# Twelve small inputs of a vision tower laid out as columns of its constants

## The chip, the cores and the metric

The kernel runs on one core of a Trainium2 chip. The core has TensorE (matrix products into PSUM banks), VectorE, ScalarE and GpSimd, and SyncE, which here only issues DMA transfers. Every engine works through its own list of instructions in order; semaphores order the engines among each other. Transfers are issued from the queues of SyncE (SP), ScalarE (ACT) or GpSimd (POOL); an issue takes the issuing engine's own time, the transfer itself is done by the core's 16 DMA engines. The metric is the time of one execution on the device in microseconds (us). The kernel of before took 1542.39 us, the median of three runs (1540.63 to 1543.84).

## The reference, cut to what matters

64 images of 96 x 96 x 3 are cut into 36 patches each (2304 tokens), and the tokens pass an embedding and two transformer layers of width 256, everything in float32:

```python
h = tok(x)                                   # layernorm(patch) * ln1_w -> @ W.T -> layernorm * ln2_w, + positions
h = h + attn0(layernorm(h))                  # 16 heads of 64; the softmax is mixed over the heads (reattn_w) and normed
h = h + tree(layernorm(h))                   # 8 trees of 255 nodes, depth 7: silu of the nodes on the path taken
h = h + attn1(layernorm(h))                  # 16 heads of 16, a softmax over the heads' tokens
h = h + moe(layernorm(h))                    # top 2 of 16 experts, hidden width 352, and two shared ones (704)
```

The small inputs are the biases and gains of these stages: ln1_w, ln2_w, the mixing weights and the norm's gains and offsets of the first attention, the output biases, the nodes' biases, the biases of the second attention's projection, of the shared experts and of the gate.

## The kernel before, in words

The tokens are worked on in 8 rounds of 8 images (288 tokens, as 3 tiles of 96 rows, or as 288 columns). For each engine a written order lists the steps of a round (PE_ORDER, ACT_ORDER, DVE_ORDER, POOL_ORDER, SP_ORDER); a mark `>` moves a step one round ahead, `<` one round behind, so that steps of up to three rounds lie side by side. Behind the rounds the 51 tiles of the experts run through a loop of their own.

Steps of the first round that matter here, in their order:

- `sums` on TensorE (line 826): the products of ln1_w with the embedding's weights; `scale` on VectorE (lines 1092 to 1096) makes the scaled weights.
- `embed0`, `embed1` (line 784): 24 matmuls, the embedding; ScalarE copies the two banks out (line 622), then `turne` transposes them (line 791).
- `patch` on VectorE: statistics of the patches (lines 1161 to 1166), and in the first round `setup` behind them: it splits the experts' biases into three bfloat16 parts (lines 1103 and 1105), waits for the small inputs, and makes from them what the later steps need (lines 1108 to 1119), the step counter `made` ending at SETUP.
- `ln2`, `ln3`, `ln4` on VectorE with GpSimd's roots between them (lines 1126, 582, 584, 1181, 1185, 1132): the embedding's layer norm, positions, and the first layer norm of the tower.
- `xA` (line 798): the transposes back, with 18 idle products ahead of them in the first round (line 766, 36 matmul records), which only keep TensorE busy. ScalarE copies the result out, having waited for `made` in the first round.
- `qk0` to `qk7` (line 862): 64 matmuls of the first attention's projection. qk0 waits in the first round for `qkv_in`, which counts both w_qkv and att_sums.
- S, T, U, M, R, N, V, W for each of four pairs of images: scores, softmax, mixing over the heads, the norm, values and the weighted sum. N (line 1243) writes the normed attention into the tile `att`, in which the row of sums and the zeros were put once by the transfer of att_sums (101 rows of 1152 floats).

SP's queue holds, in this order: the constants, w_tok, the first patches transposed and plain, w_qkv, att_sums, the nine other weights (w_out0, w_tree, w_leaf, w_in1, w_out1, w_sh1, w_sh3, w_sh2, w_gate), and behind a wait for the split the scratch writes. ScalarE's queue holds g_ln1, b_e and the twelve inputs of the list `small` ahead of ScalarE's first computation. `const` is one tile of 128 rows and 1282 columns of float32; C(name) gives a group of its columns.

Of the kernel before, what the change touches and what calls it, by code (L numbers as in the profile page):

```python
# [23 lines left out]
BF16 = mybir.dt.bfloat16  # L24
# [47 lines left out]
SPLIT = SCALED + 5  # L72
SETUP = SPLIT + 10
CLEARED = 2
# [5 lines left out]
def layout(parts):  # L80

    at, out = 0, {}
    for name, width in parts:
# [6 lines left out]
                   ("head4", 4), ("right", 2), ("below", TT), ("below16", E_), ("iota", E_),  # L90
                   ("pos", NT * D), ("minushalf", L), ("start", 1), ("third", 1), ("token", 2 * NT)])


def constants():

    c = np.zeros((128, CW), np.float32)

    def put(name, a):
        at, w = COLS[name]
        c[:a.shape[0], at:at + w] = a  # L100

    r = np.arange(128)
    put("ident", np.eye(128))
    put("ones", np.ones((128, 128)))
    pair = np.zeros((128, PT))
    for m in range(2):
        pair[m * SLOT + np.arange(L), m * L + np.arange(L)] = 1
    put("pair", pair)
    put("query", r[:, None] // H == np.arange(IG))
    put("head4", (r[:, None] % 64) // 16 == np.arange(4))  # L110
    put("below", r[:, None] < np.arange(TT))
    put("below16", r[:, None] < np.arange(E_))
    put("iota", np.tile(np.arange(E_), (128, 1)))
    put("minushalf", np.full((128, L), -0.5))
    put("start", 128 * r[:, None])
    put("third", r[:, None] // 3)
    put("token", np.tile(r[:, None] + TT * np.arange(NT) - TB, (1, 2)))

    toward = np.zeros((128, NODES), np.float32)
    rights = np.full((128, 2), 99.0)  # L120
    for node in range(NODES - 1):
        n, k = node, 0
        while n:
            up = (n - 1) // 2
            toward[up, node] = 1 if n == 2 * up + 2 else -1
            k += n == 2 * up + 2
            n = up
        rights[node % 128, node // 128] = k
    put("right", rights)
    w = np.float32(1) / np.float32(10000.0) ** (np.arange(D // 4, dtype=np.float32) / np.float32(D // 4 - 1))  # L130
    y, x = np.meshgrid(np.arange(6, dtype=np.float32), np.arange(6, dtype=np.float32), indexing="ij")
    y, x = y.reshape(-1)[:, None] * w, x.reshape(-1)[:, None] * w
    pos = np.concatenate([np.sin(x), np.cos(x), np.sin(y), np.cos(y)], 1)
    put("pos", np.tile(pos, (IB, 1)).reshape(NT, TT, D).transpose(1, 0, 2).reshape(TT, NT * D))
    empty = np.zeros((SLOT_ROWS, 2), np.float32)
    empty.view(np.int32)[:, 0] = T + np.arange(SLOT_ROWS) % 128
    return c, toward, empty

# [71 lines left out]
def phase1(nc, dram, out_dram, bank, we, we_in, load, const, C, queue, bias_parts, semaphore):  # L210
    slots, token_x = queue.slots, queue.token_x
    ctx = ExitStack()
    with ctx:  # L213
# [15 lines left out]
        def columns(parts, start, n):  # L229
# [40 lines left out]
        w_gate = sb("w_gate", [128, DC, E_])  # L270
        b_gate = sb("b_gate", [TT, E_])
        g_ln1 = sb("g_ln1", [128, KP])
        g_ln2 = sb("g_ln2", [TT, D])
        g_head = sb("g_head", [VR, H])
        b_out0 = sb("b_out0", [128, DC])
        b_tree = sb("b_tree", [128, FC])
        b_tree2 = sb("b_tree2", [128, FC])
        b_in1 = sb("b_in1", [128, 6])
        b_k1 = sb("b_k1", [128, DC, 4])
        b_q1 = sb("b_q1", [128, DC])  # L280
        b_out1 = sb("b_out1", [128, DC])
        b_sh1 = sb("b_sh1", [128, SC])
        b_sh12 = sb("b_sh12", [128, SC])
        b_sh3 = sb("b_sh3", [128, SC])
        b_sh2 = sb("b_sh2", [128, DC])
        toward = sb("toward", [128, NODES], BF16)
        wx = sb("wx", [128, H])
        wm = sb("wm", [128, 2])
# [23 lines left out]
        zb = sb("zb", [128, 2, TB])  # L312
        toward32 = th[:, :, :].rearrange("p a t -> p (a t)")[:, 0:NODES]
        dec = sb("dec", [128, TB], BF16)
# [39 lines left out]
        parts_out = semaphore("parts_out")  # L354
        small_in = semaphore("small_in")
        gain_in = semaphore("gain_in")
        cleared = semaphore("cleared")
# [95 lines left out]
        first = [(const[:, :], dram["const"]), (w_tok[:, :, :], dram["w_tok"])]  # L453
        small = [
            (wx[:, :], dram["wx"]), (toward32, dram["toward"]),
            (b_tree[:, :], dram["b_tree"]), (b_sh1[:, :], dram["b_sh1"]), (b_in1[:, :], dram["b_in1"]),
            (g_ln2[:, :], dram["g_ln2"].partition_broadcast(TT)), (g_head[:, :], dram["g_head"]),
            (b_out0[:, :], dram["b_out0"]), (b_out1[:, :], dram["b_out1"]),
            (b_sh3[:, :], dram["b_sh3"]), (b_sh2[:, :], dram["b_sh2"]), (b_gate[:, :], dram["b_gate"].partition_broadcast(TT)),
        ]  # L460
        rest = [
# [43 lines left out]
        def _(sp):  # L505
# [4 lines left out]
            def steps(s, r):  # L510
# [19 lines left out]
                if s == "load":  # L530
                    if r:

                        sp.wait_ge(sc_done.sem, sc_done.at(r - 1, PAIRS))
                    if r == 0:
                        for dst, src in first:
                            sp.dma_start(dst, src).then_inc(first_in, 16)
                    sp.dma_start(patchT, dram["patches_t"][bass.ds(r * 128, 128), :, :]).then_inc(patchT_in.sem, 16)
                    sp.dma_start(patch, dram["patches"][bass.ds(r * TT, TT), :, :]).then_inc(patch_in.sem, 16)
                    if r == 0:
                        sp.dma_start(w_qkv[:, :, :], dram["w_qkv"]).then_inc(qkv_in, 16)  # L540
                        sp.dma_start(att[:, :, :, :].rearrange("q g m i -> q (g m i)"), dram["att_sums"]).then_inc(qkv_in, 16)
                        for dst, src in rest:
                            sp.dma_start(dst, src).then_inc(rest_in, 16)
                        sp.wait_ge(made, SPLIT)
                        sp.dma_start(bias_parts, parts.rearrange("e k n -> e (k n)")).then_inc(parts_out, 16)
                        sp.dma_start(slots, dram["empty"]).then_inc(emptied, 16)
                        sp.dma_start(token_x[T:T + 128, :], dram["zeros"]).then_inc(emptied, 16)
                        sp.dma_start(out_dram[T:T + 128, :], dram["zeros"]).then_inc(emptied, 16)
# [71 lines left out]
        def _(act):  # L620
            def copy(dst, src, sem, **kw):
                nc.scalar.activation(dst, src, ACT.Identity, **kw).then_inc(sem.sem, 1)  # L622

            act.dma_start(g_ln1[:, :], dram["g_ln1"]).then_inc(gain_in, 16)
            act.dma_start(b32, dram["b_e"]).then_inc(b_in, 16)
            for dst, src in small:
                act.dma_start(dst, src).then_inc(small_in, 16)

# [132 lines left out]
        def _(pe):  # L761
# [59 lines left out]
            def sums():  # L821

                pe.wait_ge(gain_in, 16)
                pe.wait_ge(made, BANKS)
                for k in range(KP):
                    last = nc.tensor.matmul(bank[2][:, 0:D], g_ln1[:, k:k + 1].to_broadcast([128, 128]), w_tok[:, k, :],
                                            start=k == 0, stop=k == KP - 1)
                last.then_inc(summed, 1)

            def steps(s, r):  # L830
# [21 lines left out]
                if s[:2] == "qk":  # L852
                    if s == "qk0":
                        pe.wait_ge(xTA_ready.sem, xTA_ready.at(r, 2))
                        freed(hM_ready, r - 1, NT)
                        if r == 0:
                            pe.wait_ge(qkv_in, 32)
                    for c in range(2 * int(s[2:]), 2 * int(s[2:]) + 2):
# [214 lines left out]
        def _(dve):  # L1073
# [13 lines left out]
            def scale():  # L1087

                dve.wait_ge(gain_in, 16)
                dve.wait_ge(first_in, 16 * len(first))  # L1090
# [8 lines left out]
            def setup():  # L1099
# [6 lines left out]
                assert n[0] == SPLIT  # L1106
                dve.wait_ge(small_in, 16 * len(small))
                step(v.tensor_reduce(wm[:, 0:1], wx[:, :], X, ALU.add, negate=True))
# [8 lines left out]
                step(v.tensor_scalar(b_q1[:, :], b_in1[:, 0:2], 0.25, None, ALU.mult))  # L1117
                step(v.tensor_copy(toward[:, :], toward32))
                v.tensor_copy(token[:, :, :], C("token", TT).rearrange("p (e j) -> p e j", e=2)).then_inc(made, 1)
# [33 lines left out]
            def steps(s, r):  # L1153
# [82 lines left out]
                if s[0] == "N":  # L1236

                    dve.wait_ge(mix_rstd.sem, mix_rstd.at(r, 2 * p + 2))
                    if p:
                        dve.wait_ge(av_done.sem, av_done.at(r, 2 * p))  # L1240
                    for m in range(2):
                        q = slice(SLOT * m, SLOT * m + L)
                        v.tensor_tensor(att[q, :, m, :], mix[q, p % 2, :, :],  # L1243
                                        var[q, 2, :].unsqueeze(1).to_broadcast([L, H, L]), ALU.mult).then_inc(att_ready.sem, 1)
# [490 lines left out]
```

## Time and profile before

| | before |
|---|---|
| median of three runs | 1542.39 us |
| the profiled execution, its own time | 1543.84 us |
| its span, first to last instruction | 1542.0 us |
| TensorE busy | 1416.3 us, 92% of the span |
| VectorE busy | 734.9 us, 48% |
| ScalarE busy | 574.6 us, 37% |
| GpSimd busy | 431.5 us, 28% |
| mean granted clock of TensorE | 0.966 |
| moved by DMA | 66.63 MB, 43 GB/s on the mean |

The busy times are sums over the whole span. The granted clock is 1.00 at 2.4 GHz and 0.50 at 1.2 GHz. The profile tells for each idle time of an engine what ended it; a wait for many transfers is put down to the one that landed last.

### The profile page before, as it was taken

How to read it: one execution, taken by the hardware profiler on the slowest of the kernel's cores; microseconds unless marked ns; L12 is line 12 of the kernel's file. 1: busy time of each engine (PE TensorE's matmuls, PEld its weight loads, DVE VectorE, ACT ScalarE, POOL GpSimd, SP SyncE). 2: the span in 40 equal slices, each digit the busy share in tenths (PEclk: the TensorE clock that was granted, in tenths of full speed). 3: DMA queues.
4: the chain of work that ended last, by engine and by line, in shares of the span. 5: the costliest groups of instructions: out<-in, count | busy, mean ns of one | idle time of the engine just before them, and what ended most of it. 6: DMA issues, size and time to landing. Idle time of an engine off the chain costs nothing. (4 is left out here: it accounts for less than half of the span.)

```text
span 1542.0 us, 28323 instructions
## 1 busy us (share of the span) xinstructions
PE 1416.3 (92%) x10917; PEld 1006.2 (65%) x10917; DVE 734.9 (48%) x2010; ACT 574.6 (37%) x1221; POOL 431.5 (28%) x300
## 2 busy tenths in 40 slices
PE   3289889999999999999999999999889889999996
PEld 2266657766776777677667767766666656666664
DVE  3115365566566556656656565665444441222221
ACT  0033352455246245524634452463233223333332
POOL 0006042023303412340332234033100124554543
PEclk7689989999999999999999999999999999999998
DMA  8301010001001000100100010000008223333332
GB/s 288 136 1 47 1 47 1 2 9 55 1 10 55 1 2 9 55 1 10 33 23 1 9 55 1 10 9 1 2 9 326 89 86 49 54 50 56 49 56 31
DMA packets 31630, 66.63 MB, mean 43 GB/s; under 512 B 13031, under 2 KB 24439, under 8 KB 28124
## 3 DMA queue, kind: packets, MB, share of 16 engines
q1 hardware_dynamic: 18374, 51.09, 9.9%
q0 software_dynamic: 11328, 13.42, 5.5%
q8 instruction: 90, 1.47, 0.4%
q10 hardware_dynamic: 1798, 0.32, 0.1%
q14 instruction: 40, 0.33, 0.1%
HBM read 53.30 MB, written 12.11 MB: 42 GB/s over the span
## 5 line engine op out<-in xcount | busy, mean ns | idle before, releaser
L622 ACT ACTIVATE we<-bank 128x288 f32<-128x288 f32 (+3 forms) x352 | 165.5, 513 | 250.0 <-PE bank L862 91.0
L596 POOL TENSOR_TENSOR var<-var,const 100x36 f32<-100x36 f32 x32 | 202.1, 6314 | 60.0 <-DVE we L1243 58.6
L784 PE MATMUL bank<-xTB,we 128*128 128x288 f32 x704 | 199.8, 420 | 11.8 <-DVE big L1292 7.3
L784 PEld LDWEIGHTS bank<-xTB,we 128*128 128x128 f32 x704 | 128.4, 194 | 61.8 <-issue 20.2
L1570 PE MATMUL bank<-we,big 128*128 x408 | 148.0, 485 | 0.0
L862 PE MATMUL bank<-we 128*128 128x288 f32 x512 | 134.1, 414 | 1.7 <-ACT we L622 1.7
L784 PE MATMUL bank<-big,we 128*128 128x288 f32 x512 | 125.5, 406 | 0.0
L874 PE MATMUL bank<-we 128*101 128x512 f32 x256 | 120.7, 601 | 0.3
L784 PE MATMUL bank<-we 128*128 128x288 f32 x448 | 115.1, 413 | 4.5 <-DVE load L1096 3.9
L1272 DVE SCALAR_TENSOR_TENSOR big<-bank,const,zb 128x288 f32<-128x288 f32 x128 | 66.2, 518 | 102.0 <-PE bank L818 98.9
L1532 POOL DMA_INDIRECT out<-w_out,slot x51 | 81.0, 1587 | 119.6 <-ACT w_out L1648 109.7
L784 PEld LDWEIGHTS bank<-big,we 128*128 128x128 f32 x512 | 96.7, 190 | 26.0
L862 PEld LDWEIGHTS bank<-we 128*128 128x128 f32 x512 | 95.8, 192 | 26.8 <-ACT we L622 2.1
L784 PE MATMUL bank<-xTB,w_sh 128*128 128x288 f32 (+1 forms) x384 | 108.8, 431 | 2.2 <-ACT zb L622 1.4
L570 POOL TENSOR_SCALAR rsB<-mvB 96x3 f32<-96x3 f32 x16 | 3.1, 194 | 381.1 <-DVE mvB L1129 381.1
L591 POOL TENSOR_SCALAR var<-var 100x36 f32<-100x36 f32 x32 | 7.6, 238 | 361.1 <-DVE var L1235 361.1
L784 PEld LDWEIGHTS bank<-we 128*128 128x128 f32 x448 | 86.6, 194 | 32.4 <-issue 4.7
L1660 DVE SCALAR_TENSOR_TENSOR big<-big,bank 128x352 f32<-128x352 f32 x51 | 26.6, 522 | 157.3 <-ACT big L1636 157.3
L622 ACT ACTIVATE zb<-bank,b_tree 128x288 f32<-128x288 f32 x128 | 63.5, 496 | 96.7 <-PE bank L784 69.7
L1570 PEld LDWEIGHTS bank<-we,big 128*128 128x128 f32 x408 | 69.1, 189 | 37.9 <-issue 16.3
L784 PEld LDWEIGHTS bank<-xTB,w_sh 128*128 128x128 f32 (+1 forms) x384 | 66.5, 187 | 31.1 <-DVE big L1332 7.5
L1592 PE MATMUL bank<-we,big 128*128 (+1 forms) x306 | 74.7, 380 | 0.7 <-ACT big L1629 0.7
(175 smaller groups left out, 2182.6 us busy)
## 6 DMA issues: line engine op xcount, KB each, us to landing
we<-in_we SPq DMA_DIRECT2D x1, 11968.0 KB, 33.0
we<-in_patches_t SPq DMA_DIRECT2D x8, 864.0 KB, 5.4
we<-in_patches SPq DMA_DIRECT2D x8, 864.0 KB, 8.1
we<-in_we SPq DMA_DIRECT2D x1, 3264.0 KB, 13.3
we<-in_w_qkv SPq DMA_DIRECT2D x1, 3072.0 KB
token_x<-xg SPq DMA_DIRECT2D x8, 288.0 KB, 2.9
out<-big SPq DMA_DIRECT2D x8, 288.0 KB, 2.9
we<-in_we SPq DMA_DIRECT2D x1, 2176.0 KB, 12.5
```

Source lines behind the costliest of these rows:

```text
L570: nc.gpsimd.tensor_scalar(mid, var_ap, 1.0, eps, ALU.mult, ALU.add).then_inc(done.sem, 1)
L591: nc.gpsimd.tensor_scalar(var[:, 1, :], var[:, 0, :], 1.0 / H, 1e-3, ALU.mult, ALU.add).then_inc(mix_rstd.sem, 1)
L596: nc.gpsimd.tensor_tensor(var[:, 2, :], var[:, 1, :], minus[0:SP2, 0:L], ALU.pow).then_inc(mix_rstd.sem, 1)
L622: nc.scalar.activation(dst, src, ACT.Identity, **kw).then_inc(sem.sem, 1)
L784: last = nc.tensor.matmul(dst, weight[0:n, k, cols], x[0:n, k, :], start=k == 0, stop=k == chunks - 1)
L862: last = nc.tensor.matmul(bank[c % 2][:, 0:TB], w_qkv[:, k, c * 128:(c + 1) * 128], images[:, k, :, 0:L], start=k == 0, stop=k == DC - 1)
L874: last = nc.tensor.matmul(bank[n][0:VR, :], xTA[:, k, 2 * SLOT * p:2 * SLOT * p + VR], w_qkv[:, k, 2 * INNER + 512 * n:2 * INNER + 512 * ( ...
L1272: v.scalar_tensor_tensor(big[:, e, :], bank[7][:, 0:TB], C("right")[:, e % 2:e % 2 + 1], zb[:, e % 2, :], ALU.is_equal, ALU.mult).then_inc ...
L1532: nc.gpsimd.indirect_dma_start(out=out_dram, out_offset=bass.IndirectOffsetOnAxis(ap=slot[:, x.s, 0:1].bitcast(I32), axis=0), in_=yx[:, x. ...
L1570: last = nc.tensor.matmul(dst, xgT[:, x.k, m, :], weight(e, 128, a + m * INTER, INTER), start=False, stop=m == DC - 1)
L1592: last = nc.tensor.matmul(y_bank[x.b], axT[0:part[c], x.k, c, :], weight(e, part[c], W2 + c * D, D), start=c == 0, stop=c == IC - 1)
L1660: v.scalar_tensor_tensor(ax[:, x.b, 0:INTER], ax[:, x.b, 0:INTER], 1.0, z1_bank[x.b], ALU.add, ALU.mult).then_inc(silu_done, 1)
```

## The change

All inputs of the list `small`, and g_ln1 with them, become columns of the array of constants, which grows from 1282 to 1760 columns; there were twelve in the list and g_ln1 was a transfer of its own. g_ln2 and b_gate, which a transfer had spread over 96 rows, are tiled on the host; att's companion g_head is placed in 101 of the rows. `toward`, which was sent as 256 columns of float32 and cast to bfloat16 on VectorE, is sent as bfloat16 pairs in 128 columns, and the cast goes (SETUP is one less). The semaphores small_in and gain_in and their waits go. The transfer of att_sums stays and gets a semaphore of its own, sums_in; qk0 waits for w_qkv alone, and VectorE waits for sums_in ahead of N0 in the first round.

```diff
-                   ("pos", NT * D), ("minushalf", L), ("start", 1), ("third", 1), ("token", 2 * NT)])
+                   ("pos", NT * D), ("minushalf", L), ("start", 1), ("third", 1), ("token", 2 * NT),
+                   ("wx", H), ("b_tree", FC), ("b_sh1", SC), ("b_in1", 6), ("g_head", H), ("b_out0", DC), ("b_out1", DC),
+                   ("b_sh3", SC), ("b_sh2", DC), ("g_ln1", KP), ("b_gate", E_), ("g_ln2", D), ("toward", NODES // 2)])
...
+    for name, a in given.items():
+        put(name, a)
+    put("toward", (toward.view(np.uint32) >> 16).astype(np.uint16).view(np.float32))
...
-        b_gate = sb("b_gate", [TT, E_])
-        g_ln1 = sb("g_ln1", [128, KP])
-        g_ln2 = sb("g_ln2", [TT, D])
-        g_head = sb("g_head", [VR, H])
+        b_gate = C("b_gate", TT)
+        g_ln1 = C("g_ln1")
+        g_ln2 = C("g_ln2", TT)
+        g_head = C("g_head", VR)
...
-        toward = sb("toward", [128, NODES], BF16)
-        wx = sb("wx", [128, H])
+        toward = C("toward").bitcast(BF16)
+        wx = C("wx")
...
-        small = [
-            (wx[:, :], dram["wx"]), (toward32, dram["toward"]),
-            (b_tree[:, :], dram["b_tree"]), (b_sh1[:, :], dram["b_sh1"]), (b_in1[:, :], dram["b_in1"]),
-            (g_ln2[:, :], dram["g_ln2"].partition_broadcast(TT)), (g_head[:, :], dram["g_head"]),
-            (b_out0[:, :], dram["b_out0"]), (b_out1[:, :], dram["b_out1"]),
-            (b_sh3[:, :], dram["b_sh3"]), (b_sh2[:, :], dram["b_sh2"]), (b_gate[:, :], dram["b_gate"].partition_broadcast(TT)),
-        ]
...
-                        sp.dma_start(att[:, :, :, :].rearrange("q g m i -> q (g m i)"), dram["att_sums"]).then_inc(qkv_in, 16)
+                        sp.dma_start(att[:, :, :, :].rearrange("q g m i -> q (g m i)"), dram["att_sums"]).then_inc(sums_in, 16)
...
-            act.dma_start(g_ln1[:, :], dram["g_ln1"]).then_inc(gain_in, 16)
             act.dma_start(b32, dram["b_e"]).then_inc(b_in, 16)
-            for dst, src in small:
-                act.dma_start(dst, src).then_inc(small_in, 16)
...
-                pe.wait_ge(gain_in, 16)
...
-                            pe.wait_ge(qkv_in, 32)
+                            pe.wait_ge(qkv_in, 16)
...
-                dve.wait_ge(gain_in, 16)
...
-                dve.wait_ge(small_in, 16 * len(small))
...
-                step(v.tensor_copy(toward[:, :], toward32))
...
+                    if r == 0 and p == 0:
+                        dve.wait_ge(sums_in, 16)
```

## Rows read from the trace of the kernel before

**Rows 1.** Busy time by stretch: stretch, us, busy (x count) of PE, PEld, DVE, ACT, POOL; clock, DMA share, GB/s.
```profile
472.00:644.00 172.00, 169.48 (x1466) 121.69 (x1465) 105.63 (x283) 80.81 (x168) 57.26 (x29) 1.00 0.09 27
```
**Rows 2.** Waits of 0 to 80 us: us in total, times, longest.
```profile
DVE wm L1108 <- DMA b_gate<-in_b_gate: 45.2, 1, 45.2
ACT L622 <- issue: 42.2, 1, 42.2
...
PE bank L826 <- DMA we<-in_w_tok: 7.8, 1, 7.8
```
**Rows 3.** Timeline of 0 to 75 us: start, duration, engine, line, operation, count, idle before.
```profile
3.88 21.78 SPq L543 DMA_DIRECT2D we<-in_w_out  x1
...
5.34 26.81 ACTq L627 DMA_DIRECT2D b_out<-in_b_out  x2
...
16.16 8.64 PE L784 MATMUL bank<-we 128*128 128x288 f32 x24 [3.88 <-DVE load L1096]
...
22.52 0.51 DVE L1103 CAST big<-hB 16x704 bf16<-16x704 f32 x1
...
38.91 7.85 SPq L543 DMA_DIRECT2D w_gate<-in_w_gate  x1
42.16 1.28 ACT L622 ACT_TABLE_LOAD   x1 [42.16 <-issue]
...
45.53 9.48 PE L766 MATMUL bank<-const 128*128 128x256 f32 x36
...
68.27 0.17 DVE L1108 TENSOR_REDUCE wm<-wx 128x1 f32<-128x16 f32 x1 [45.24 <-DMA b_gate<-in_b_gate]
...
70.94 1.09 DVE L1126 BATCH_NORM_STATS2 stA<-bank 96x6 f32<-96x256 f32 x3
```
**Rows 4.** Timeline of 70 to 135 us.
```profile
80.67 1.19 PE L798 MATMUL bank<-const,we 96*128 96x96 f32 x6 [25.65 <-DVE we L1132]
...
82.73 17.49 PE L862 MATMUL bank<-we 128*128 128x288 f32 x64 [0.87 <-ACT we L622]
...
121.08 0.34 SPq L537 DMA_DIRECT2D we<-in_patches_t  x1
...
123.45 1.53 DVE L1243 TENSOR_TENSOR we<-we,var 36x576 f32<-36x576 f32 x2
```
**Rows 5.** DMA: queues in 60 to 68 us; w_gate's issue (KB, us to landing).
```profile
q1 hardware_dynamic: 43, 0.20, 6.1%
q10 hardware_dynamic: 42, 0.00, 0.3%
...
w_gate<-in_w_gate SPq DMA_DIRECT2D x1, 16.0 KB, 30.6
```
**Rows 6.** DMA in 0 to 8 us, ScalarE's queue q10 there, and 22 to 24 us.
```profile
DMA packets 708, 2.12 MB, mean 264 GB/s; under 512 B 329, under 2 KB 350, under 8 KB 708
...
q10 hardware_dynamic: 334, 0.08, 4.4%
...
DMA packets 45, 0.05 MB, mean 26 GB/s; under 512 B 29, under 2 KB 35, under 8 KB 45
```
**Rows 7.** Timeline of 135 to 215 us, the same steps in the next round.
```profile
151.78 0.41 ACT L622 ACTIVATE we<-bank 128x288 f32<-128x288 f32 x1 [6.24 <-PE bank L784]
...
152.25 0.86 PE L791 MATMUL bank<-const,we 128*96 128x128 f32 x6 [0.50 <-ACT we L622]
...
165.87 0.66 PE L798 MATMUL bank<-const,we 96*128 96x96 f32 x6
...
167.34 15.79 PE L862 MATMUL bank<-we 128*128 128x288 f32 x64 [0.80 <-ACT we L622]
```
**Rows 8.** Stretches of 1 us, TensorE alone: busy, granted clock, DMA share, GB/s.
```profile
86.00:87.00 1.00, 1.00 (x5) 0.90 0.00 0
...
103.00:104.00 1.00, 1.00 (x7) 0.64 0.00 0
```
**Rows 9.** VectorE's groups by line: count, busy us, mean ns, idle before.
```profile
L1181 DVE SCALAR_TENSOR_TENSOR we<-bank,mvA,g_ln 96x256 f32<-96x256 f32 x24 | 10.1, 473 | 22.7 <-POOL rsA L584 22.7
L1185 DVE SCALAR_TENSOR_TENSOR we<-we,rsA,const 96x256 f32<-96x256 f32 x24 | 10.1, 472 | 0.0
```

More of the change, by code:

```diff
@@ L72 @@
 SPLIT = SCALED + 5
-SETUP = SPLIT + 10
+SETUP = SPLIT + 9
 CLEARED = 2
@@ L90, with constants @@
                    ("head4", 4), ("right", 2), ("below", TT), ("below16", E_), ("iota", E_),
-                   ("pos", NT * D), ("minushalf", L), ("start", 1), ("third", 1), ("token", 2 * NT)])
-def constants():
+                   ("pos", NT * D), ("minushalf", L), ("start", 1), ("third", 1), ("token", 2 * NT),
+                   ("wx", H), ("b_tree", FC), ("b_sh1", SC), ("b_in1", 6), ("g_head", H), ("b_out0", DC), ("b_out1", DC),
+                   ("b_sh3", SC), ("b_sh2", DC), ("g_ln1", KP), ("b_gate", E_), ("g_ln2", D), ("toward", NODES // 2)])
+def constants(given):
     c = np.zeros((128, CW), np.float32)
@@ L136, in constants @@
     empty.view(np.int32)[:, 0] = T + np.arange(SLOT_ROWS) % 128
-    return c, toward, empty
+    return c, empty
 def program(nc, dram, out_dram):
@@ L270, in phase1 @@
         w_gate = sb("w_gate", [128, DC, E_])
-        b_gate = sb("b_gate", [TT, E_])
-        g_ln1 = sb("g_ln1", [128, KP])
-        g_ln2 = sb("g_ln2", [TT, D])
-        g_head = sb("g_head", [VR, H])
-        b_out0 = sb("b_out0", [128, DC])
-        b_tree = sb("b_tree", [128, FC])
+        b_gate = C("b_gate", TT)
+        g_ln1 = C("g_ln1")
+        g_ln2 = C("g_ln2", TT)
+        g_head = C("g_head", VR)
+        b_out0 = C("b_out0")
+        b_tree = C("b_tree")
         b_tree2 = sb("b_tree2", [128, FC])
-        b_in1 = sb("b_in1", [128, 6])
+        b_in1 = C("b_in1")
         b_k1 = sb("b_k1", [128, DC, 4])
         b_q1 = sb("b_q1", [128, DC])
-        b_out1 = sb("b_out1", [128, DC])
-        b_sh1 = sb("b_sh1", [128, SC])
+        b_out1 = C("b_out1")
+        b_sh1 = C("b_sh1")
         b_sh12 = sb("b_sh12", [128, SC])
-        b_sh3 = sb("b_sh3", [128, SC])
-        b_sh2 = sb("b_sh2", [128, DC])
-        toward = sb("toward", [128, NODES], BF16)
-        wx = sb("wx", [128, H])
+        b_sh3 = C("b_sh3")
+        b_sh2 = C("b_sh2")
+        toward = C("toward").bitcast(BF16)
+        wx = C("wx")
         wm = sb("wm", [128, 2])
@@ L312, in phase1 @@
         zb = sb("zb", [128, 2, TB])
-        toward32 = th[:, :, :].rearrange("p a t -> p (a t)")[:, 0:NODES]
         dec = sb("dec", [128, TB], BF16)
@@ L354, in phase1 @@
         parts_out = semaphore("parts_out")
-        small_in = semaphore("small_in")
-        gain_in = semaphore("gain_in")
+        sums_in = semaphore("sums_in")
         cleared = semaphore("cleared")
@@ L1685, in column @@
         return out.reshape(chunks, 128).T
-    const, toward, empty = constants()
     f = np.float32
@@ L1708 @@
     sums[L, :, 0] = sums[SLOT + L, :, 1] = 1
+    const, empty = constants({
+        "wx": np.tile(a["L0_attn_reattn_w"], (IG, 1)), "b_tree": column(tree_b.reshape(-1), FC), "b_sh1": column(a["L1_ffn_sb1"], SC),
+        "b_in1": column(in1_b, 6), "g_head": np.concatenate([g, b[:1], np.zeros((SLOT - L - 1, H), f), g, b[:1]]),
+        "b_out0": column(a["L0_attn_b_out"], DC), "b_out1": column(a["L1_attn_b_out"], DC), "b_sh3": column(a["L1_ffn_sb3"], SC),
+        "b_sh2": column(a["L1_ffn_sb2"], DC), "g_ln1": column(a["L0_tok_ln1_w"], KP),
+        "b_gate": np.tile(a["L1_ffn_gate_b"], (TT, 1)), "g_ln2": np.tile(a["L0_tok_ln2_w"], (TT, 1)),
+    })
@@ L1709 @@
     arrays = {
-        "const": const, "toward": toward,
+        "const": const,
         "patches_t": a["x"].reshape(NB, IB, 3, 6, 16, 6, 16).transpose(0, 2, 4, 6, 1, 3, 5).reshape(NB, KP, 128, TB).transpose(0, 2, 1, 3).reshape(NB * 128, KP, TB),
         "patches": a["x"].reshape(B, 3, 6, 16, 6, 16).transpose(0, 2, 4, 1, 3, 5).reshape(NB, NT, TT, PD).transpose(0, 2, 1, 3).reshape(NB * TT, NT, PD),
-        "w_tok": rows(a["L0_tok_W"].T), "g_ln1": column(a["L0_tok_ln1_w"], KP), "g_ln2": a["L0_tok_ln2_w"],
@@ L1714 @@
-        "w_qkv": rows(a["L0_attn_w_qkv"]), "w_out0": rows(a["L0_attn_w_out"]), "b_out0": column(a["L0_attn_b_out"], DC),
-        "g_head": np.concatenate([g, b[:1], np.zeros((SLOT - L - 1, H), f), g, b[:1]]), "att_sums": sums.reshape(VR, -1),
-        "wx": np.tile(a["L0_attn_reattn_w"], (IG, 1)),
-        "w_tree": rows(tree.reshape(-1, D).T), "b_tree": column(tree_b.reshape(-1), FC),
+        "w_tok": rows(a["L0_tok_W"].T),
+        "w_qkv": rows(a["L0_attn_w_qkv"]), "w_out0": rows(a["L0_attn_w_out"]),
@@ L1718 @@
+        "att_sums": sums.reshape(VR, -1),
+        "w_tree": rows(tree.reshape(-1, D).T),
         "w_leaf": rows(leaf.reshape(D, -1).T),
-        "w_in1": rows(in1.T), "b_in1": column(in1_b, 6), "w_out1": rows(a["L1_attn_w_out"].T), "b_out1": column(a["L1_attn_b_out"], DC),
+        "w_in1": rows(in1.T), "w_out1": rows(a["L1_attn_w_out"].T),
         "w_sh1": rows(a["L1_ffn_sw1"]), "w_sh3": rows(a["L1_ffn_sw3"]), "w_sh2": rows(sh2),
-        "b_sh1": column(a["L1_ffn_sb1"], SC), "b_sh3": column(a["L1_ffn_sb3"], SC), "b_sh2": column(a["L1_ffn_sb2"], DC),
@@ L1722 @@
-        "w_gate": rows(a["L1_ffn_gate_w"]), "b_gate": a["L1_ffn_gate_b"],
+        "w_gate": rows(a["L1_ffn_gate_w"]),
         "we": we, "b_e": np.concatenate([a["L1_ffn_b1"], a["L1_ffn_b3"]], 1), "empty": empty, "zeros": np.zeros((128, D), f),
```

## The prediction

> **What bounds the kernel now.** I read the busy times by stretch first. In the middle of the kernel TensorE works 169.48 of 172 us [rows 1], so little is to be had there by waiting less. The start is different: the waits of the first 80 us [rows 2] show VectorE idle 45.2 us until the transfer of b_gate has landed, and ScalarE doing nothing for 42.2 us. The timeline of the first 75 us [rows 3] puts them in order. ScalarE's queue issues its small transfers, and the issue of the two b_out takes 26.81 us; SP's issue of w_out0 takes 21.78 us. So ScalarE, whose first work is to copy the embedding out of PSUM, is stuck in its issues until 42. TensorE has finished the embedding at 16.16 + 8.64 = 24.80. VectorE ends its last work of line 1103 at 22.52 + 0.51 = 23.03 and then waits for all twelve small transfers until 68.27. It has eleven short operations of setup to do, and the layer norm of the embedding (I call its start ln2) follows at 70.94. TensorE gets its first real work after that at 80.67 (line 798) and starts the qkv product, qk0, at 82.73 [rows 4]. This is one path: from 7.8 (TensorE's first matmul, released by w_tok, rows 2) to 24.80 it is work, from there to 68.27 it is waiting, and everything later hangs on it.
>
> Why did the small transfers take until 68? In the stretch 60 to 68 us [rows 5] SP's queue has 43 packets of 0.20 MB and a share of 6.1% of 16 engines. One engine of 16 is 6.25%, so a single DMA engine is still working, at 25 GB/s (0.20 MB in 8 us), and 42 small packets of ScalarE's queue pass beside its 43 large ones, one to one. att_sums, 101 rows of 1152 floats, is 465 KB, and 18.6 us at that rate. Of the same height is g_head on ScalarE's queue, also of 101 rows, and both blocked issues of rows 3 come right behind these two in their queues. The change removes the transfer of g_head and keeps that of att_sums. The Trainium skill has a rule for it (DMA: Bandwidth & Descriptors, section "Why a DMA increments its semaphore by 16 and not by 1"): a transfer is spread over the largest number of engines up to 16 that divides its outer count, and for the prime 101 that is one. By that rule, the trace agrees with its 6.1%.
>
> **The change, part by part.** The sum is made against the profiled execution: span 1542.0 us, own time 1543.84, the highest of the three, whose median is 1542.39. The difference is then taken from the median.
>
> *Front, up to the embedding.* The constants grow by 478 columns of 128 x 4 bytes, 245 KB. The first 8 us move 264 GB/s on the mean, start-up included [rows 6]; at that rate this is 0.93 us, and since w_tok is queued behind the constants, TensorE's first matmul can move by as much. Against it goes what ScalarE's queue no longer sends: its packets had 4.4% of the engines in these 8 us [rows 6], 0.35 us. So the front lies between a gain of 0.35 and a loss of 0.93; I take a loss of 0.4, nearer to the bytes than to the packets. The total doesn't grow to speak of (toward and g_ln2 were 224 KB themselves), so the patches, behind w_tok, land about as before.
>
> *ScalarE's copies.* With one issue left (b_e) ScalarE is free after about 2 us, and its table load (1.28 us in rows 3) has 20 us of room. In the next round the copy begins 0.47 us before the transposes of line 791, which take 0.86 us at full clock [rows 7]. New: the embedding ends at 24.80 + 0.4 = 25.20, copy 0.47, transposes 0.86: ln2 begins at 26.53.
>
> *VectorE's setup.* It no longer waits, so it begins at 23.03 + 0.4 = 23.43 and takes 70.94 - 68.27 = 2.67 us, or less, as the cast of toward goes. It ends by 26.1, 0.4 us ahead of ln2, hidden behind ScalarE's copy and the transposes. Were the patches to land later than the 0.4 us counted, it would show, one for one. ln2 moves from 70.94 to 26.53, by 44.4 us.
>
> *From ln2 to qk0.* 80.67 - 70.94 = 9.73 us of VectorE and GpSimd stay: 36.26. TensorE's 36 idle products of line 766 (9.48 us in rows 3) follow the transposes of line 791, from 26.53 to 36.01 at the latest, and end in time by 0.2 us; if they took longer, it would cost that much. The transposes of line 798 with what follows up to qk0 took 82.73 - 80.67 = 2.06 us after 20 us of idleness, and 167.34 - 165.87 = 1.47 in the next round [rows 4, 7]: 0.6 gained. qk0 starts at 37.7, 45.0 us earlier.
>
> *TensorE's clock.* Before, qk0 began at the low clock, 1.2 GHz, which rose within 86 to 87 us [rows 8]; the product took 17.49 us against 15.79 in the next round [rows 4, 7]. After the change TensorE has worked until about 36 and should start at 2.4 GHz. But short idle times cost the clock elsewhere: within 103 to 104 us it falls [rows 8], 3 us behind the end of the dense product of line 862 at 100.2 and although TensorE works again. Between the transposes of 165.87 and the product of 167.34 it holds. The gap here is of the same size. So the gain lies between 0 and 1.7; I take the middle, 0.9.
>
> *The new wait at N0.* It stands on VectorE ahead of line 1243. Behind it are N0's two multiplications, the following softmax steps on VectorE's queue, and through att_ready the first product W0 of TensorE. It is reached at 123.45 [rows 4] - 45.9 = 77.5. att_sums is queued ahead of w_out0 and all others on SP's queue, and the last of these, w_gate, landed at 38.91 + 30.6 = 69.5 [rows 3, 5]. So the wait costs nothing, with 8 us to spare at the least. SP's next loads were issued at 121.08 and come at about 75.2, again behind that drain; they meet free engines.
>
> *qk0 waits for w_qkv alone.* In 22 to 24 us all 45 packets are under 8 KB [rows 6]; w_qkv has rows of 24 KB for a partition and so was in by 22. qk0 wants it at 37.7: 15 us to spare.
>
> *The rest.* The columns of the constants are read in all rounds. Line 1181 reads g_ln2 from its own tile, line 1185 reads pos from the constants, at the same shape: 473 and 472 ns [rows 9]. The place costs nothing. From qk0 on the work keeps its distances and moves as a block.
>
> Sum: 44.4 + 0.6 + 0.9 = 45.9 us. Own time 1497.9, median 1542.39 - 45.9 = 1496.5.
>
> **The rivals.**
>
> *The single engine still holds qk0 (3%).* If the wait for w_qkv ended only with the drain of 69.5, qk0 would start at about 70, 12.7 us earlier than before: 1529.7. For it: one engine is that late. Against it: w_qkv is queued ahead of att_sums, and its large packets had ended by 22.
>
> *The sums come too late for N0 (4%).* If the one engine serves att_sums slower than before, the new wait takes the place of the old one. Up to 77.5 this is free; landing at 82 it would cost 4.5, 1501. For it: the transfer keeps its shape, and the engine has 18.6 us of it. Against it: the drain of all that is queued ended 8 us sooner. The skill's rule of the one engine (same page and section) speaks for this rival, as the change leaves the 101 rows as they are; by it too the time is 18.6 us at the rate of rows 5, and the sum stays.
>
> *ScalarE is freed only in part (3%).* If not its list of issues but the load on the DMA engines kept it (b_e or the table load late like the rest), the copies would still begin at 42.16 + 1.28 = 43.4. VectorE's wait would be gone, and ln2 would begin at about 43.4 + 0.8 + 0.9 = 45.1 instead of 70.94: 25.8 gained, 1516.6. For it: the table load stands at 42 in rows 3. Against it: it stands right behind the last issue, and the long issue is the one behind g_head.
>
> *Slower than before (1%).* Operands in the wide constants are slower to read. In the rounds there are 128 path products, 64 + 24 + 48 + 8 reads on VectorE and 64 biases on ScalarE: 336 operations. If each were on the path and cost x more, the 45.9 us would be gone at x = 137 ns, and from 146 ns on the kernel would be measurably slower; at 200 ns it would be at 1542.4 - 45.9 + 67.2 = 1563.7. Rows 9 stand against it with 1 ns between the two places.
>
> That the change does less than it says is in the first and third of these: the twelve transfers are surely gone, only what they hid can differ.
>
> **How the numbers follow.** Forecast 89%, the others 3, 4, 3 and 1%. The forecast's own ends: front -0.35 to 0.93 around 0.4, clock 0 to 1.7 around 0.9, and 3.2 us between the three runs of before; to that I add an estimated 1 us each way, since falls of the clock like that at 103 us cost about 1.7 us apiece (the same half clock for the same 3 us as ahead of 86) and may come or stay away in a moved program. Together some 4 us to either side, and upward on to 1502.5 to take in most of the late sums: 1491.5 to 1502.5. A measurement tells 0.2%, 3.1 us, from no change: faster 98%, same 1%, slower 1%.
>
> **What would show it.** VectorE's setup should begin at 23 to 24 us with no wait for a DMA; ScalarE's two copies lie between 20 and 26 us; the transposes of line 791 begin at about 25.7, ln2 at 26 to 27, qk0 at 37 to 39 us, taking 15.8 us if the clock held and up to 17.5 if not. N0 shows no wait for att_sums. The tail of one engine is still there, to about 70 us, now beside running work. From qk0 to the end the distances are those of before within 2 us. A first matmul later than 8.8 us, or TensorE idle before qk0 with a DMA as its releaser, would show me wrong.

## The result

| | before | after |
|---|---|---|
| median of the runs taken together | 1541.51 us (4 runs, 1533.42 to 1543.84) | 1496.76 us (4 runs, 1493.1 to 1498.75) |
| profiled execution: own time, span | 1543.84, 1542.0 us | 1493.1, 1491.3 us |
| mean granted clock of TensorE | 0.966 | 0.983 |

The ratio is 0.9714, with a 95% interval of 0.969 to 0.9738: the kernel has become faster by 2.9%, 44.8 us by the medians. The forecast was 1496.5. The two profiled executions lie further apart than that, 50.7 us by their spans; where the 6 us between the two numbers come from is part of what follows.

The timeline of the first 45 us of the changed kernel, with the columns of [rows 3] (the lines have moved: 777, 784, 759, 791 and 854 are the embedding, its transposes, the idle products, xA's transposes and the first product of the attention):

```profile
1.15 1.28 ACT L618 ACT_TABLE_LOAD   x1 [1.15 <-PEq L1720]
...
4.22 19.61 SPq L539 DMA_DIRECT2D we<-in_w_out  x1
...
7.52 4.85 PE L818 MATMUL bank<-we,const 128*128 128x256 f32 x12 [7.52 <-DMA we<-in_w_tok]
...
16.25 8.82 PE L777 MATMUL bank<-we 128*128 128x288 f32 x24 [3.89 <-DVE load L1087]
...
23.16 0.17 DVE L1098 TENSOR_REDUCE wm<-const 128x1 f32<-128x16 f32 x1
...
25.11 0.41 ACT L618 ACTIVATE we<-bank 128x288 f32<-128x288 f32 x1 [2.50 <-PE bank L777]
...
25.57 0.86 PE L784 MATMUL bank<-const,we 128*96 128x128 f32 x6 [0.50 <-ACT we L618]
...
26.27 7.94 PE L759 MATMUL bank<-const 128*128 128x256 f32 x36
26.53 1.09 DVE L1115 BATCH_NORM_STATS2 stA<-bank 96x6 f32<-96x256 f32 x3 [1.07 <-PE bank L784]
...
36.25 0.69 PE L791 MATMUL bank<-const,we 96*128 96x96 f32 x6 [2.04 <-DVE we L1121]
...
37.80 7.53 PE L854 MATMUL bank<-we 128*128 128x288 f32 x23 [0.87 <-ACT we L618]
```

ScalarE has its table at 2.4 us and copies as soon as TensorE is done; VectorE's setup starts at 23.16 with no idle time in its row, where [rows 3] had 45.24 us for b_gate. ln2 stands at 26.53 and qk0 at 37.80, against 70.94 and 82.73. SP's issue of w_out0 is still blocked, for 19.61 us. At N0 nothing waits (same view, 45 to 130 us), and SP's next loads go out ahead of it:

```profile
74.80 0.34 SPq L533 DMA_DIRECT2D we<-in_patches_t  x1
...
77.15 1.53 DVE L1234 TENSOR_TENSOR we<-we,var 36x576 f32<-36x576 f32 x2
```

The DMA queues of the changed kernel, over the whole span (packets, MB, share of 16 engines), with the issue of w_qkv (KB, us to landing), and then 22 to 24 us:

```profile
q1 hardware_dynamic: 18374, 51.34, 10.2%
...
q10 hardware_dynamic: 32, 0.05, 0.0%
...
we<-in_w_qkv SPq DMA_DIRECT2D x1, 3072.0 KB, 17.5
...
q1 hardware_dynamic: 11, 0.05, 6.3%
```

ScalarE's queue, with 334 packets in the first 8 us alone before [rows 6], has 32 in all. w_qkv lands at 3.27 + 17.5 = 20.8. Between 22 and 24 us a single engine of sixteen works (6.3%), at 25 GB/s: that is att_sums, eleven packets in 2 us, while fifteen engines have nothing to do because SP can't get the next issue out.

The reads from the constants in the rounds, VectorE's groups by line, the two places of [rows 9]:

```profile
L1170 DVE SCALAR_TENSOR_TENSOR we<-bank,mvA,const 96x256 f32<-96x256 f32 x24 | 10.1, 474 | 22.3 <-POOL rsA L580 22.3
L1174 DVE SCALAR_TENSOR_TENSOR we<-we,rsA,const 96x256 f32<-96x256 f32 x24 | 10.1, 473 | 0.0
```

### The profile page after: what moved, and what is told of

Read it like the earlier page. It is cut to its first block and busy times, and to the rows that moved or that the text cites. A ratio compares the mean times of both kernels' runs of the same rounds, so it can differ in the third digit from the quotient of the medians.

```text
span 1491.3 us, 28308 instructions
## 1 busy us (share of the span) xinstructions
PE 1409.1 (94%) x10917; PEld 1002.0 (67%) x10917; DVE 735.1 (49%) x2009; ACT 574.0 (38%) x1221; POOL 431.8 (29%) x300
## 5 line engine op out<-in xcount | busy, mean ns | idle before, releaser
L1651 DVE SCALAR_TENSOR_TENSOR big<-big,bank 128x352 f32<-128x352 f32 x51 | 26.6, 522 | 157.3 <-ACT big L1627 157.3
L777 PEld LDWEIGHTS bank<-xTB,w_sh 128*128 128x128 f32 (+1 forms) x384 | 65.7, 185 | 30.6 <-DVE big L1323 7.8
## 6 DMA issues: line engine op xcount, KB each, us to landing
we<-in_we SPq DMA_DIRECT2D x1, 11968.0 KB, 33.2
we<-in_w_qkv SPq DMA_DIRECT2D x1, 3072.0 KB, 17.5
```

The lines of the kernel that those rows point to most:

```text
L777: last = nc.tensor.matmul(dst, weight[0:n, k, cols], x[0:n, k, :], start=k == 0, stop=k == chunks - 1)
L1651: v.scalar_tensor_tensor(ax[:, x.b, 0:INTER], ax[:, x.b, 0:INTER], 1.0, z1_bank[x.b], ALU.add, ALU.mult).then_inc(silu_done, 1)
```

## The experiments

The theory: the gain is the pair of waits at the start, of which the later one counts. ScalarE was held by its blocked issues, VectorE by the landing of the small transfers, and att_sums on one engine would hold qk0 next if the two transfers still shared a semaphore. Ten kernels were run on the chip, each beside the kernel before; the ratios are to that kernel.

### The second part undone, and the second part alone

The changed kernel with one line more:

```diff
                             pe.wait_ge(qkv_in, 16)
+                            pe.wait_ge(sums_in, 16)
```

> The changed kernel with the second part undone: qk0 waits again for w_qkv and att_sums both. Theory (att_sums is served by one engine in the order of SP's queue, directly behind that engine's share of w_qkv): the sixteenth engine has 18.6 us of it from about 20 us on, so it lands at 39 to 41 and qk0, which the changed kernel starts at 37.8, starts at 39.5 to 41.5; 1496.8 + 1.5 to 3.5, say 1499. Rival 1 (the transfer is served last, up to the drain of the engine at 68 to 70): qk0 at 68 to 70, 1528. Rival 2 (the separate semaphore is worth nothing): qk0 at 37.8, 1497.

Measured: 1508.82 us, ratio 0.9795 (0.9766 to 0.9825). In its timeline qk0 starts with the landing of att_sums as its releaser:

```profile
48.17 17.94 PE L855 MATMUL bank<-we 128*128 128x288 f32 x64 [11.15 <-DMA we<-in_att_sums]
```

So the separate semaphore is worth 48.17 - 37.80 = 10.4 us inside the changed kernel. Neither of my times was met: both rivals fall, and of the theory the order holds (the transfer is served in its place and not last) but not its size, as it lands at 48.2 and not at 39 to 41. The DMA view of this kernel for 30 to 34 us tells why:

```profile
DMA packets 104, 1.39 MB, mean 347 GB/s; under 512 B 10, under 2 KB 10, under 8 KB 23
```

The transfers that run beside it then have packets of 16 KB; those between 2 and 8 KB are att_sums': 23 - 10 = 13 in 4 us, 3.3 to the microsecond. Between 22 and 24 us, with the other engines idle, it was 5.5. My 18.6 us used the rate of the lone engine for all of it. The two rates account for the landing: some 22 packets by 24 us, and the other 79 at 3.3 to the microsecond take 24 us more.

The other way round, the kernel before with the second part alone (sums_in for att_sums, waited for at N0):

> The kernel before with the second part alone: att_sums on its own semaphore, waited for at N0; the small transfers stay on ScalarE's queue. Theory: qk0 starts at 82.7 because of ScalarE and VectorE, 40 us after both transfers have landed, so nothing changes: 1541.5, within 3 us of the kernel before, ln2 at 70.9. Rival (the part gives its own share of the gain): 1525 or less.

Measured: 1541.75, ratio 1.0009 (0.9992 to 1.0026); ln2 at 70.11. If att_sums lands here as in the kernel above, at 48.2, qk0 comes over 30 us after it. The part is worth nothing alone and 10.4 us beside the first.

### ScalarE freed alone, and the wait removed alone

The kernel before, the small transfers moved from ScalarE's queue to the end of SP's weights:

```diff
                             sp.dma_start(dst, src).then_inc(rest_in, 16)
+                        for dst, src in small:
+                            sp.dma_start(dst, src).then_inc(small_in, 16)
...
-            for dst, src in small:
-                act.dma_start(dst, src).then_inc(small_in, 16)
```

> The kernel before with the twelve small transfers issued from SP's queue behind the nine weights, and no longer from ScalarE's: ScalarE is free early, but VectorE's setup still waits for all twelve. Theory (the wait of the setup is the later of the two, ScalarE's issues are hidden behind it): the embedding is copied at 22 to 26 us, but the setup starts at 70 to 75, when the one engine has drained, now with the small packets at the end of its ring; ln2 at 73 to 78, 1541.5 + 2 to 7, say 1546. Rival (ScalarE's blocked issues were the loss): ln2 near 27, 1497.

Measured: 1544.78, ratio 1.0045 (1.0026 to 1.0064), slightly slower. From its timeline:

```profile
1.63 1.28 ACT L624 ACT_TABLE_LOAD   x1 [1.63 <-PEq L1725]
...
25.20 0.86 PE L791 MATMUL bank<-const,we 128*96 128x128 f32 x6 [0.50 <-ACT we L624]
...
73.09 0.17 DVE L1108 TENSOR_REDUCE wm<-wx 128x1 f32<-128x16 f32 x1 [49.04 <-DMA b_gate<-in_b_gate]
```

ScalarE is free at 3 us and the embedding is transposed at 25.2, as in the changed kernel (25.57); nothing of it reaches the end, since the setup waits until 73.09. The transfers were moved, not taken out, and land 4.8 us later than before, which is about what the kernel lost.

And the changed kernel with the twelve transfers put back on ScalarE's queue, into space that nobody reads before the first tree step (this kernel sends more than it needs, nothing is left out):

```diff
             act.dma_start(b32, dram["b_e"]).then_inc(b_in, 16)
+            for dst, src in small:
+                act.dma_start(dst, src).then_inc(small_in, 16)
```

> The changed kernel with the twelve small transfers put back on ScalarE's queue, into space that nobody reads until the first tree step; the setup uses the columns of the constants and waits for none of them. Theory (ScalarE's issues stall behind g_head's 101 rows until about 42 us, and only then does it copy the embedding): copies at 43.5, ln2 at 45 to 46, qk0 at 56 to 57; the gain left is 26 of 44.8 us: 1516. Rival 1 (ScalarE's stall cost nothing, only the wait for the small transfers did): 1497. Rival 2 (the load on the DMA engines delays ScalarE whoever issues): would have shown in the changed kernel already.

Measured: 1507.67, ratio 0.9797 (0.9775 to 0.982).

```profile
5.09 23.44 ACTq L632 DMA_DIRECT2D th<-in_old_b_out  x2
...
33.19 1.28 ACT L628 ACT_TABLE_LOAD   x1 [33.19 <-issue]
...
36.86 1.09 DVE L1129 BATCH_NORM_STATS2 stA<-bank 96x6 f32<-96x256 f32 x3 [10.12 <-PE bank L798]
...
48.14 15.79 PE L868 MATMUL bank<-we 128*128 128x288 f32 x64 [0.87 <-ACT we L628]
```

The stall behind g_head is there again, 23.44 us, and ScalarE's issues cost the path 48.14 - 37.80 = 10.3 us. That is less than the 18 to 19 us expected: ScalarE is free at 33.2 and not at 42, since the last two issues did not block this time (b_gate 0.53 us; [rows 3] end ScalarE's issues at 42.16). This list is one transfer shorter than that of before (g_ln1 stays a column); whether that is why its last issues don't block was not tested.

Together: of the 44.9 us at qk0, the landing of the small transfers is what the path had to lose first; with it gone, ScalarE's issues are worth 10.3 and the shared semaphore of qk0 10.4, and neither gives anything while the setup still waits for that landing. The 10.3 is for issues that end at 33.2; what issues up to 42, as before, would cost was not measured.

### The 101 rows

The kernel before, g_head alone sent as 96 and 5 rows:

```diff
-            (g_head[:, :], dram["g_head"]),
+            (g_head[0:TT, :], dram["g_head"][0:TT, :]), (g_head[TT:VR, :], dram["g_head"][TT:VR, :]),
```

> The kernel before with g_head alone sent as two transfers, 96 and 5 rows; all else as before. Theory (ScalarE's long issue is the queue of one DMA engine filled by g_head's 101 packets; the rest of the small packets pass one to one beside SP's packets, and on the one engine that are att_sums' 101): the issues of the small transfers no longer block for long, ScalarE copies the embedding at 22 to 26 us, and the small transfers land at 34 to 40, ln2 at 37 to 43 and qk0 at 48 to 54: 1539 - 29 to 35, say 1507. Rival 1 (the load of the DMA engines, not the 101 rows, blocks ScalarE and delays the small transfers): within 3 us of the kernel before, 1539. Rival 2 (g_head was all of it): as fast as the changed kernel, 1495.

Measured: 1513.37, ratio 0.9821 (0.9785 to 0.9857).

```profile
5.91 0.83 ACTq L627 DMA_DIRECT2D b_out<-in_b_out  x2
...
10.68 8.35 ACTq L627 DMA_DIRECT2D b_gate<-in_b_gate  x1
...
41.69 0.17 DVE L1108 TENSOR_REDUCE wm<-wx 128x1 f32<-128x16 f32 x1 [18.27 <-DMA b_gate<-in_b_gate]
...
56.14 17.58 PE L862 MATMUL bank<-we 128*128 128x288 f32 x64 [0.87 <-ACT we L622]
```

The issue of the two b_out falls from 26.81 us [rows 3] to 0.83, so the 101 packets of g_head were what blocked it. The list is so long that it still blocks later, for 8.35 us at b_gate, but ScalarE is free at 19.05, before the embedding ends. The setup begins at 41.69 instead of 68.27. A transfer of 6.3 KB in an unlucky shape thus cost this kernel 26 us. The time was 6 us above the expected 1507, since the landing came 4.7 us behind the middle of my range of 34 to 40; by the trace qk0 gained 82.73 - 56.14 = 26.6 us, by the medians the kernel 25.8.

Both 101-row transfers sent as 96 and 5:

> The kernel before with g_head and att_sums both sent as 96 and 5 rows. Theory (the small packets pass one to one beside SP's packets, so they need SP's queue to have sent about as many: some 110 for each engine): SP's issue of w_out0 no longer blocks, the nine weights follow at once, the DMA is done by about 50, but now all engines have large packets while the small ones wait, so that these land at 38 to 46, later than with g_head alone split; qk0 at 52 to 60, 1515. Rival (without the 101 rows on one engine nothing holds the small transfers): they land before 27, qk0 at 38, 1495.

Measured: 1513.09, ratio 0.983 (0.9809 to 0.9851).

```profile
4.54 0.36 SPq L544 DMA_DIRECT2D we<-in_w_out  x1
...
44.31 0.17 DVE L1109 TENSOR_REDUCE wm<-wx 128x1 f32<-128x16 f32 x1 [20.63 <-DMA b_gate<-in_b_gate]
...
58.76 18.38 PE L863 MATMUL bank<-we 128*128 128x288 f32 x64 [0.87 <-ACT we L623]
```

w_out0 is issued in 0.36 us instead of 21.78. All weights move without a gap, and the small transfers still land at 44.3 only, 2.6 us later than with att_sums left as it was. So the rival falls: a second thing besides the 101 rows holds small transfers, the large packets beside them. The queues of this kernel in 24 to 30 us (packets, MB, share of 16 engines) show the same number of packets from SP's queue q1 and from ScalarE's q10:

```profile
q1 hardware_dynamic: 200, 2.38, 97.4%
q10 hardware_dynamic: 200, 0.10, 5.9%
```

In 20 to 24 us, with SP blocked and most engines free, ScalarE's queue passed 1125 packets in the kernel with g_head alone split; here, with SP's queue full, it passed 192, beside 192 of SP's. Laid out as columns they don't have that path at all, and this is 16 us more than the split gives.

### What is left of att_sums, and the clock

The changed kernel with att_sums in two parts:

```diff
-                        sp.dma_start(att[:, :, :, :].rearrange("q g m i -> q (g m i)"), dram["att_sums"]).then_inc(sums_in, 16)
+                        for rows_ in (slice(0, TT), slice(TT, VR)):
+                            sp.dma_start(att[rows_, :, :, :].rearrange("q g m i -> q (g m i)"), dram["att_sums"][rows_, :]).then_inc(sums_in, 16)
```

> The changed kernel with att_sums sent as 96 and 5 rows. Theory (what is left of the one engine is hidden: its drain at 70 is waited for by nobody until the first attention's output needs the weights at about 110): SP's issue of w_out0 no longer takes 20 us, the DMA is done by about 50 instead of 70, and the time is that of the changed kernel, within 2 us. Rival (the 15 idle engines of 20 to 24 us, or the tail beside the work, cost something): 2 us or more faster.

Measured: 1497.52, ratio 0.9725 (0.9699 to 0.975), the same as the changed kernel run again on the same chip (below). SP's issue takes 0.36 us, and in 60 to 68 us no data packet is left, only two of instructions. What the stall and the tail cost is hidden.

```profile
4.64 0.36 SPq L540 DMA_DIRECT2D we<-in_w_out  x1
...
q8 instruction: 2, 0.03, 1.9%
```

The changed kernel with more idle products in the first round:

```diff
-            chains = {"xA": (0, 0, 18), ...
+            chains = {"xA": (0, 0, 22), ...
...
                     if s == "qk0":
+                        if r == 0:
+                            idle_products(2, 1)
```

> The changed kernel with more idle products in the first round: 22 instead of 18 ahead of the transposes of xA, and one ahead of qk0. Theory (in the changed kernel the clock fell within qk0, at 38.9, after two idle times of TensorE): the idle times shrink from 2.0 and 0.9 to 0.2 and 0.4 us, the clock holds through qk0, which then takes 15.8 instead of 17.4 us, and N0 comes 1.6 us earlier; the median 1.6 us below the changed kernel's on the same chip, if the falls of the later rounds don't differ. Rival (the fall has another cause than the idle times): qk0 takes 17.4 again, and the time is the same or up to 0.5 us longer.

Measured: 1496.74, ratio 0.9723 (0.9701 to 0.9744).

```profile
35.90 0.69 PE L791 MATMUL bank<-const,we 96*128 96x96 f32 x6 [0.40 <-DVE we L1123]
...
37.45 15.79 PE L856 MATMUL bank<-we 128*128 128x288 f32 x64 [0.41 <-ACT we L618]
```

The idle times shrink as meant, and qk0 takes 15.79 us. But in the following kernel, which has neither edit, it takes 15.8 us too:

> The changed kernel itself, unaltered, on the chip of the three kernels before this one, to compare them with. Expected 1497, 0.971 of the kernel before; in its profile qk0 at 37.8, while the distances behind it can differ from the first profile by up to 5 us with the clock's falls. If they don't differ, the 5.8 us by which the first pair of profiles drew further apart behind qk0 belong to the change.

Measured: 1497.52, ratio 0.9731 (0.9709 to 0.9753). In its profile ln2 is at 27.40 and qk0 at 38.68, ending at 54.46:

```profile
38.68 6.57 PE L854 MATMUL bank<-we 128*128 128x288 f32 x26 [0.87 <-ACT we L618]
```

I had expected 37.8 again; the start differs by 0.9 us between two executions of one program. The clock of TensorE within qk0, by stretch (columns as in [rows 1]), first in the first profile of the changed kernel:

```profile
38.00:39.00 1.00, 1.00 (x5) 0.79 (x5) 0.53 (x1) 0.00 (x0) 0.00 (x0) 0.94 1.01 358
39.00:40.00 1.00, 1.00 (x4) 0.71 (x3) 0.00 (x0) 0.41 (x1) 0.00 (x0) 0.50 0.85 286
...
42.00:43.00 1.00, 1.00 (x5) 0.70 (x5) 0.00 (x0) 0.30 (x1) 0.00 (x0) 0.85 0.97 365
```

and then in the second, of the same kernel:

```profile
38.00:43.00 5.00, 4.32 (x18) 3.43 (x19) 0.75 (x1) 2.00 (x6) 0.00 (x0) 1.00 0.98 344
```

The same program fell to 1.2 GHz within qk0 in one execution and stayed at 2.4 GHz in the other. So the pair of traces can't say what the idle products do, and the timed runs show no difference: 1496.74 against 1497.52, the intervals nearly the same. The same holds for both edits together, which is the lowest median of all but not beyond noise:

> Both edits of the two kernels before this one, on the changed kernel: att_sums in 96 and 5 rows and the five more idle products. Theory: the gains add up, 0 and 1.6 us: 1.6 us below the changed kernel on the same chip. Rival: no difference that can be measured, since the clock's falls in later rounds move by more.

Measured: 1494.39, ratio 0.972 (0.9699 to 0.974), against 0.9731 (0.9709 to 0.9753) of the changed kernel.

## Why the prediction was right, and where not

**The path up to ln2 was right, the hundredth was luck.** ln2 came at 26.53 as forecast, by terms that each missed a little, and at 27.40 in the second profile of the same kernel. The first matmul was not 0.4 later but 0.28 earlier (7.52 after 7.80), while the product of the sums took 4.85 instead of some 4.5 us; the embedding ended at 16.25 + 8.82 = 25.07 instead of 25.20. In the seven traces of the changed kernel and its variants the embedding took 7.47 to 9.11 us, far more of a spread than the front's 0.4. The first matmul came at 7.52 to 7.64 in the six of them that send no small transfers, and at 7.45 to 7.82 in the five traces of the kernel before and its variants: the 245 KB more cost nothing that shows, and the term should have stood at 0.

**The term from ln2 to qk0 was right:** 36.25 - 26.53 = 9.72, qk0 at 37.80 for 37.7. The idle products took 7.94 us, at the high clock, and the setup was hidden: VectorE idles 1.07 us ahead of ln2.

**The clock was the step that failed.** I gave it 0 to 1.7 us at qk0, with 0.9 taken, and an estimated 1 us each way for the rest. In the first pair of profiles it gave nothing within qk0 (end of the product 100.22 before, 55.28 after: 44.94, as at its start), and 5.8 us further on, where I had said that the distances would be those of before within 2 us. Lining up the same steps shows where: TensorE's transposes of line 798 (791 after) at three places, before and after,

```profile
267.90 0.66 PE L798 MATMUL bank<-const,xg 96*128 96x96 f32 x6
...
741.26 0.66 PE L798 MATMUL bank<-const,we 96*128 96x96 f32 x6
...
1236.81 0.72 PE L798 MATMUL bank<-const,xg 96*128 96x96 f32 x6 [0.52 <-DVE xg L1132]
```

```profile
218.72 0.66 PE L791 MATMUL bank<-const,xg 96*128 96x96 f32 x6
...
690.36 0.66 PE L791 MATMUL bank<-const,we 96*128 96x96 f32 x6
...
1186.09 0.71 PE L791 MATMUL bank<-const,xg 96*128 96x96 f32 x6 [0.51 <-DVE xg L1121]
```

The distance is 49.2, 50.9 and 50.7 us; at the transposes of round one (165.87 in [rows 7], 119.57 after) it was 46.3. Each step is a stretch in which the kernel before had the low clock and the changed one had not:

```profile
220.00:230.00 10.00, 6.88 (x15) 3.38 (x14) 6.15 (x12) 1.89 (x4) 3.94 (x3) 0.66 0.01 2
...
725.00:730.00 5.00, 5.00 (x86) 3.58 (x84) 4.55 (x26) 1.19 (x3) 0.00 (x0) 0.71 0.02 5
```

```profile
170.00:180.00 10.00, 6.89 (x25) 3.82 (x24) 5.49 (x12) 4.55 (x11) 4.57 (x2) 1.00 0.27 65
...
675.00:680.00 5.00, 5.00 (x99) 4.26 (x98) 4.33 (x27) 1.61 (x5) 0.00 (x0) 1.00 0.02 4
```

These are the same steps, 50 us apart. Is it the change? The changed kernel run again had a span of 1495.7 us, 4.4 more than its first, though nothing in it differs, and the 11 runs of the kernel before beside it lie between 1534.44 and 1543.89. So 5 us and more come and go between executions of one program; an estimate of 1 us was too small. That it is the clock is borne out by the two extremes of these 11: the granted clock was 0.973 in the fastest and 0.966 in the slowest.

The steps themselves can be tested too. From the transposes of round one to the three places above it was 102.0, 575.4 and 1070.9 us in the kernel before, 99.2, 570.8 and 1066.5 in the changed kernel, and 99.2, 570.8 and 1070.4 in its second profile (120.33 to 219.48, 691.09 and 1190.72). So the gain of 4.6 us up to the second place comes again in the changed kernel's second profile, which gives 3.9 of it back on the way to the third. But the kernel before with the second part alone, whose start is as late as before, doesn't have the long distances either:

```profile
164.72 0.66 PE L799 MATMUL bank<-const,we 96*128 96x96 f32 x6
...
263.55 0.66 PE L799 MATMUL bank<-const,xg 96*128 96x96 f32 x6
...
735.41 0.66 PE L799 MATMUL bank<-const,we 96*128 96x96 f32 x6
...
1234.76 0.71 PE L799 MATMUL bank<-const,xg 96*128 96x96 f32 x6 [0.52 <-DVE xg L1133]
```

It has 98.8, 570.7 and 1070.0. The first step, from the end of qk0 to the transposes of round one, is no other: 65.7 us before and 64.3 in the changed kernel, but 65.9 in its second profile and 64.3 (100.40 to 164.72) with the second part alone. So each of these steps comes without the shorter start too. The medians differ by 44.8 us in the first comparison and 41.5 in the last (1539.02 and 1497.52); qk0's start moved by 44.9 in the first pair of traces, and by 44.1 with the second profile. That leaves no sign of a gain beyond qk0.

**That the time was met to 0.3 us is in part luck.** The gain forecast was 45.9, that of the medians 44.8. The term of 0.9 for the clock gave nothing, and the fourth run of the kernel before brought its median down from the 1542.39 that I subtracted from to 1541.51, by the same 0.9.

**The wait at N0 costs nothing, as forecast.** The margin was wider than the 8 us of the bound, as att_sums lands at 48.2 (in the kernel that waits for it) and N0 comes at 77.2. That the transfer takes 18.6 us was wrong beside other traffic, as told above. By the Trainium skill (DMA: Bandwidth & Descriptors, section "Why a DMA increments its semaphore by 16 and not by 1") 101 rows go to one engine and 96 to sixteen; the traces agree, with 6.3% of 16 engines busy in 22 to 24 us with the 101 rows, and no tail in 60 to 68 us without them. The packets of that tail are no longer att_sums': it had landed at 48.2 in the kernel that waits for it, and what the engine works off then are its shares of the weights queued behind it.

**The reason given for the blocked issues was right for the largest of them** (26.81 us before, 0.83 with g_head split), and incomplete for the landing: the prediction held the one late engine alone responsible for the 68 us. With both transfers split the small ones still land at 44.3, as they pass one to one beside the large packets of SP's queue.

**The rivals.** The one in which ScalarE stays held was priced at 1516.6; brought about on purpose it measures 1507.7, as its term, ScalarE's release, was taken at 43.4 and came at 34.5. The slower reading of the constants is refuted: 474 and 473 ns where there were 473 and 472.

## What to carry to other kernels

Look at the start of a kernel as a path of its own: an engine that issues a list of small transfers ahead of its first work pays for them when one blocks, and what waits for the whole list waits for its last packet, in the queue's own time. Small constants belong as columns into one wide array that is loaded anyway, and a transfer's row count should divide well: 5 of 101 rows sent apart freed 26 us here. When two waits lie over each other, removing the earlier gives nothing and the shared semaphore behind them gives nothing either, until the last one is gone; then each is worth what it hides.

## What the hardware showed that I had not expected

- One DMA engine moved att_sums' packets at 5.5 to the microsecond while the other fifteen were idle and at 3.3 while they worked.
- One blocked issue left nearly the whole DMA idle: for some 4 us (20 to 24) fifteen engines of the changed kernel had nothing, with eight megabytes of weights waiting behind SP's issue of w_out0.
- Small packets on a second queue took until 44 us with 16 engines passing both queues one to one (200 and 200 packets in 6 us), although their bytes are 0.3 MB: beside large packets their time followed from their count.
- The same program ran qk0 at 2.4 GHz throughout in one execution (15.8 us) and at 1.2 GHz for a part of it in another (17.5 us); two executions of the program differed by 4.4 us of 1491.3 (mean granted clock 0.983 and 0.980).
